# Block solve in layer 1: unit columns added by DVE instead of TensorE, merges on nonzero blocks only, new stage order

**Profile.** How to read it: one execution, slowest core, us unless ns; L and a number is a source line. 1 busy time by engine, 2 the same in 40 slices (tenths; PEclk the granted TensorE clock), 3 DMA queues, 4 the chain that set the end, 5 groups by cost and what they waited for, 6 DMA issues and landing times. The chain is left out here.

```text
span 415.2 us, 7986 instructions; the slowest of 8 cores (405.5 to 415.2 us)
## 1 busy us (share of the span) xinstructions
PE 377.0 (91%) x3027; PEld 309.0 (74%) x3027; DVE 237.4 (57%) x464; ACT 239.8 (58%) x500; POOL 257.8 (62%) x224
## 2 busy tenths in 40 slices
PE   3789889999999999999999987949999999898993
PEld 3788787998779977797568637748878887556782
DVE  1575657287744787645453266628555775455534
ACT  3786428953577445864345514577767866446660
POOL 0585859768794799944770831945959854332432
PEclk9999659999999999999999999969999999999998
DMA  7999140300008500390004508997797964000001
GB/s 158 330 299 245 35 124 2 103 2 2 2 0 232 164 2 2 104 276 3 2 2 125 172 8 193 292 303 220 224 267 189 232 111 151 2 0 2 0 2 51
DMA packets 11702, 48.08 MB, mean 116 GB/s; under 512 B 1296, under 2 KB 1808, under 8 KB 9872
## 3 DMA queue, kind: packets, MB, share of 16 engines
q1 hardware_dynamic: 11664, 47.57, 40.9%
HBM read 47.04 MB, written 0.52 MB: 115 GB/s over the span
## 5 line engine op out<-in xcount | busy, mean ns | idle before, releaser
L523 PE MATMUL bank<-xh,w_high 128*128 128x256 f32 x192 | 63.0, 328 | 4.3 <-POOL w_low L1079 1.7
L523 PE MATMUL bank<-xl,w_high 128*128 128x256 f32 x192 | 56.8, 296 | 0.0
L523 PE MATMUL bank<-xh,w_low 128*128 128x256 f32 x192 | 56.7, 295 | 0.0
L1079 POOL TENSOR_TENSOR w_low<-wp,w_high 128x512 fp32r<-128x512 f32 x32 | 40.4, 1280 | 18.8 <-ACT w_high L801 18.8
L1579 POOL TENSOR_TENSOR rot<-rot 128x1024 f32<-128x1024 f32 (+1 forms) x16 | 29.4, 1845 | 34.3 <-DVE rot L1494 34.3
L523 PEld LDWEIGHTS bank<-xh,w_high 128*128 128x128 f32 x192 | 38.9, 203 | 5.8 <-issue 4.0
L523 PEld LDWEIGHTS bank<-xl,w_high 128*128 128x128 f32 x192 | 39.4, 205 | 0.5 <-issue 0.5
L523 PEld LDWEIGHTS bank<-xh,w_low 128*128 128x128 f32 x192 | 39.3, 205 | 0.0
L736 PE MATMUL bank<-wo,at 128*128 128x512 f32 x64 | 33.5, 618 | 0.2 <-DVE at L1043 0.2
L1079 POOL TENSOR_TENSOR w_low<-wz,w_high 128x512 fp32r<-128x512 f32 x16 | 20.3, 1278 | 20.4 <-ACT w_high L801 20.3
L989 DVE CAST tc<-bank 128x128 f16<-128x128 f32 x56 | 16.2, 289 | 21.0 <-PE bank L617 20.2
(11 more groups left out here) (261 smaller groups left out, 1147.1 us busy)
## 6 DMA issues: line engine op xcount, KB each, us to landing
wp<-in_W_qkv SPq DMA_DIRECT2D x8, 512.0 KB, 13.1
wp<-in_W_qkv SPq DMA_DIRECT2D x4, 1024.0 KB, 14.1
wz<-in_W_z SPq DMA_DIRECT2D x4, 1024.0 KB, 9.9
wo<-in_W_out SPq DMA_DIRECT2D x4, 1024.0 KB, 10.1
wkq<-in_w_kc_q SPq DMA_DIRECT2D x4, 768.0 KB, 10.0
wkv<-in_WgT SPq DMA_DIRECT2D x6, 512.0 KB, 7.3
wp<-in_WqT SPq DMA_DIRECT2D x6, 512.0 KB, 7.9
wkv<-in_WuT SPq DMA_DIRECT2D x5, 512.0 KB, 11.3
```

The source lines that it names most:

```text
L523: ins = pe.matmul(bank, w[:, k, :], x[:, k, :], start=(k == 0 and part == 0), stop=(k == DC - 1 and part == 2))
L1079: pool.tensor_tensor(wl[n % RING], raw_tile(n), wh[n % RING].bitcast(F32), ALU.subtract).then_inc(g_wl, 1)
```

**Starting point.**

| what | value |
|---|---|
| median of 3 runs | 416.89 us (416.52 to 417.69) |
| profiled execution, its own time | 417.05 us |
| its span, slowest core (all cores) | 415.2 us (405.5 to 415.2) |
| granted clock, slowest core (all cores) | 0.968 (0.968 to 0.990) |
| busy PE / PEld / DVE / ACT / POOL | 377.0 / 309.0 / 237.4 / 239.8 / 257.8 us |
| busy PE, 80 to 200 us | 119.1 of 120 us |
| PE in 40 to 60 us | 16.64 of 20 us, granted clock 0.60 |
| POOL masks (`mask`), line 1115 | 24 operations, 27.2 us busy, 1158 ns each |
| DVE copy of a `jac` step, line 989 | 56 operations, 289 ns each |
| PE waits in layer 1 for that copy | 3.1 us in 8 waits, the longest 0.4 us |

**Computes.**

```python
def step(S, inp):
    qt, kt, vt, gt, bt = inp
    S = S * jnp.exp(gt)[..., None, None]
    v_adj = (vt - jnp.einsum('bhk,bhkv->bhv', kt, S)) * bt[..., None]
    S = S + kt[..., None] * v_adj[..., None, :]
    o = jnp.einsum('bhk,bhkv->bhv', qt, S)
    return (S, o)
...
_, o = lax.scan(step, S0, (qs, ks, vs, gs, bs))
...
x = _layernorm(x + _L0_attn_ref(...))
x = _layernorm(x + _L0_xattn_ref(...))
x = _layernorm(x + _L0_ffn_ref(...))
```

**Modification.** The mask of the level from 32 to 64 and that of the level from 64 to 128 become one mask, so `mask` has two levels of its own and POOL runs 16 of its operations for 24. In steps 0 to 13 of `jac` the product of the identity goes, and DVE adds the unit columns while it moves the bank to `tc`; the last step keeps the product. At the second and third merge only blocks that aren't zero are computed: 32x32 and 64x64 products that write parts of partitions and banks, and the results are copied to their places in T and its transpose, so that nothing is added and no product of the identity is needed there. `LAYER_1` is another order of the same stages, less the four masks (`mask` .3). First the list's head and the core of the code:

```diff
-PACK16 = (("ident16", (P,)), ("never16", (HG, P)), ("masks16", (4, P)), ("unit16", (2 * HG, BLK)),
+PACK16 = (("ident16", (P,)), ("never16", (HG, P)), ("masks16", (3, P)), ("unit16", (2 * HG, BLK)),
     for n in (32, 64, 128):
         masks.append(up & (i // n == t // n) & (i // (n // 2) != t // (n // 2)))
+    masks = masks[:2] + [masks[2] | masks[3]]
     c["masks16"] = np.stack([-m.astype(np.float16) for m in masks], axis=1)
...
-gate.0.0 pj.0.0.0 gate.0.1 tap.0.0 pj.0.0.1 gate.0.2 pj.0.1.0 conv.0.0.1 pj.0.1.1 split.2 conv.0.0.2 conv.0.0.3
-conv.0.1.1 gate.0.3 pj.0.2.0 pj.0.2.1 split.3 tap.0.1 gate.0.4 pj.0.3.0 pj.0.3.1 pj.0.4.0 conv.0.1.2 conv.0.1.3
...
+gate.0.0 gate.0.1 gate.0.2 conv.0.0.1 conv.0.0.2 conv.0.0.3 tap.0.0 split.2 conv.0.1.1 split.3 conv.0.1.2 pj.0.0.0
+tap.0.1 conv.0.1.3 conv.0.2.1 conv.0.2.2 pj.0.0.1 pj.0.1.0 pj.0.1.1 conv.0.2.3 gate.0.3 gate.0.4 conv.0.3.1 tap.0.2
+conv.0.3.2 split.4 pj.0.2.0 split.5 conv.0.3.3 conv.0.4.1 tap.0.3 pj.0.2.1 conv.0.4.2 pj.0.3.0 silu.0.0 pj.0.3.1
...
-        mneg = [sb(f"mneg{n}", [P, 2, HG, P], F16) for n in range(4)]
+        mneg = [sb(f"mneg{n}", [P, 2, HG, P], F16) for n in range(3)]
...
+        merged = {0: (), 1: [(slice(s, s + 32), slice(s + 32, s + 64)) for s in (0, 64)], 2: [(slice(0, 64), slice(64, P))]}
...
-                    pe.matmul(FC[:, 0:2 * HG * BLK], ident16, unit16.rearrange("p h t -> p (h t)"),
-                              start=True, stop=True, skip_group_check=True)
+                    last = n == JAC - 1
+                    if last:
+                        pe.matmul(FC[:, 0:2 * HG * BLK], ident16, unit16.rearrange("p h t -> p (h t)"),
+                                  start=True, stop=True, skip_group_check=True)
                     for u in range(2 * HG):
                         ins = pe.matmul(FC[:, u * BLK:(u + 1) * BLK], mneg[0][:, u // HG, u % HG, :],
                                         unit16[:, u, :] if n == 0 else tc[:, u, :],
-                                        start=False, stop=True, skip_group_check=True)
+                                        start=not last, stop=True, skip_group_check=last)
                     ins.then_inc(p_j, 1)
 
                 def turn(f, q):
                     ins.then_inc(p_tt, 1)
 
                 def lev_y(f, q, l):
+                    pe.wait_ge(g_mask, f * 4 + (2, 4, 4)[l])
+                    if l == 0:
+                        pe.wait_ge(d_tt, f + 1)
+                        pe.wait_ge(d_a, f * 2 + 2)
+                        pe.wait_ge(d_tb, f * 2 + 2)
+                    if l == 1:
+                        for s, n in ((d_T, 2 * f + 1), (a_T, f + 1), (d_TT, 3 * f + 1), (a_TT, 3 * f + 1)):
+                            pe.wait_ge(s, n)
+                    if l == 2:
+                        for s, n in ((d_T, 2 * f + 2), (d_TT, 3 * f + 2), (a_TT, 3 * f + 2)):
+                            pe.wait_ge(s, n)
                     for c in range(2):
-                        pe.wait_ge(g_mask, f * 6 + 2 * l + 2)
-                        if l == 0:
-                            pe.wait_ge(d_tt, f + 1)
-                            pe.wait_ge(d_a, f * 2 + 2)
-                        else:
-                            pe.wait_ge((d_T, a_T)[c], f * 2 + l)
-                            if c == 0:
-                                pe.wait_ge(d_TT, f * 3 + l)
+                        bk = (FA, FB)[c]
                         for h in range(HG):
-                            ins = pe.matmul((FA, FB)[c][:, h * P:(h + 1) * P], mneg[l + 1][:, c, h, :], tf[:, c, h, :],
-                                            start=True, stop=True)
+                            if l == 0:
+                                ins = pe.matmul(bk[:, h * P:(h + 1) * P], mneg[1][:, c, h, :], tf[:, c, h, :],
+                                                start=True, stop=True)
+                            for a, b in merged[l]:
+                                w = b.stop - b.start
+                                ins = pe.matmul(bk[b, h * w:(h + 1) * w], mneg[2][a, c, h, b], tf[a, c, h, a],
+                                                start=True, stop=True)
                         ins.then_inc(p_y, 1)
 
                 def lev_t(f, q, l):
-                    for c in range(2):
-                        pe.wait_ge((d_y, a_y)[c], f * 3 + l + 1)
-                        if l:
-                            pe.wait_ge((d_TT, a_TT)[c], f * 3 + l)
-                        else:
-                            pe.wait_ge(d_tb, f * 2 + 2)
-                        if c == 0 and l:
-                            pe.wait_ge(a_TT, f * 3 + l)
-                        if l < 2:
+                    if l == 0:
+                        for c in range(2):
+                            pe.wait_ge((d_y, a_y)[c], f * 3 + 1)
                             bk = (FC, FB)[c]
                             if c:
                                 pe.matmul(bk, ident16, tf[:, c].rearrange("p h t -> p (h t)"),
                                                 start=(c == 0), stop=True, skip_group_check=(c > 0))
                             ins.then_inc(p_T, 1)
                             if c == 1:
-                                pe.wait_ge(d_T, f * 2 + l + 1)
-                        bk = (FA, FC)[c]
-                        if c:
-                            pe.matmul(bk, ident16, tt[q][:, c].rearrange("p h t -> p (h t)"),
-                                      start=True, stop=True, skip_group_check=True)
-                        for h in range(HG):
-                            ins = pe.matmul(bk[:, h * P:(h + 1) * P], yl[:, c, h, :], tt[q][:, c, h, :],
-                                            start=(c == 0), stop=True, skip_group_check=(c > 0))
-                        ins.then_inc(p_TT, 1)
+                                pe.wait_ge(d_T, f * 2 + 1)
+                            bk = (FA, FC)[c]
+                            if c:
+                                pe.matmul(bk, ident16, tt[q][:, c].rearrange("p h t -> p (h t)"),
+                                          start=True, stop=True, skip_group_check=True)
+                            for h in range(HG):
+                                ins = pe.matmul(bk[:, h * P:(h + 1) * P], yl[:, c, h, :], tt[q][:, c, h, :],
+                                                start=(c == 0), stop=True, skip_group_check=(c > 0))
+                            ins.then_inc(p_TT, 1)
+                    if l == 1:
+                        pe.wait_ge(d_y, f * 3 + 2)
+                        pe.wait_ge(a_y, f * 3 + 2)
+                        a, b = merged[1][0]
+                        for c in range(2):
+                            for h in range(HG):
+                                n = c * HG + h
+                                ins = pe.matmul(FC[b, n * 32:(n + 1) * 32], tt[q][b, c, h, b], yl[b, c, h, 0:32],
+                                                start=True, stop=True)
+                        ins.then_inc(p_T, 1)
+                        for bk, (a, b) in ((FB, merged[1][1]), (FA, merged[1][0])):
+                            for c in range(2):
+                                for h in range(HG):
+                                    n = c * HG + h
+                                    ins = pe.matmul(bk[a, n * 32:(n + 1) * 32], yl[b, c, h, 0:32], tt[q][b, c, h, b],
+                                                    start=True, stop=True)
+                            ins.then_inc(p_TT, 1)
+                    if l == 2:
+                        a, b = merged[2][0]
+                        for c in range(2):
+                            pe.wait_ge((d_y, a_y)[c], f * 3 + 3)
+                            for h in range(HG):
+                                ins = pe.matmul((FA, FC)[c][a, h * 64:(h + 1) * 64], yl[b, c, h, 0:64], tt[q][b, c, h, b],
+                                                start=True, stop=True)
+                            ins.then_inc(p_TT, 1)
 
...
                 def lev_y(f, q, l):
                     act.wait_ge(p_y, f * 6 + 2 * l + 2)
-                    act.activation(flat(yl[:, 1]), FB, ACT.Copy).then_inc(a_y, 1)
+                    if l == 0:
+                        act.activation(flat(yl[:, 1]), FB, ACT.Copy).then_inc(a_y, 1)
+                    else:
+                        w = 32 * l
+                        rows = slice(0, P) if l == 1 else slice(64, P)
+                        act.activation(yl[rows, 1, :, 0:w], FB[rows, 0:HG * w].rearrange("p (h t) -> p h t", t=w),
+                                       ACT.Copy).then_inc(a_y, 1)
 
                 def lev_t(f, q, l):
-                    if l < 2:
-                        act.wait_ge(p_T, f * 4 + 2 * l + 2)
+                    if l == 0:
+                        act.wait_ge(p_T, f * 3 + 2)
                         act.activation(flat(tf[:, 1]), FB, ACT.Copy).then_inc(a_T, 1)
-                    act.wait_ge(p_TT, f * 6 + 2 * l + 2)
 ```

(98 more changed lines are left out.)

**Outcome.** The kernel now needs 0.75% less time.

| | before | changed |
|---|---|---|
| median of 5 runs each | 416.52 us (415.51 to 417.69) | 413.53 us (412.41 to 414.64) |
| ratio, 95% interval | | 0.9925 (0.9897 to 0.9953) |
| span of the slowest core, profiled | 415.2 us | 411.8 us |
| mean span of the 8 cores, profiled | 411.3 us | 408.4 us |
| busy PE / DVE / ACT / POOL | 377.0 / 237.4 / 239.8 / 257.8 | 371.8 / 233.1 / 234.8 / 248.6 |

The kernel is 3.0 us faster; 10 us were forecast, and the range began at 396 us and held the time.

What follows compares the result with a forecast made beforehand. TensorE was taken to bound layer 1. The terms 5 us (identity products in `jac`) + 3 us (merge identity products) + 2 us (smaller tiles) made 10 us, most of it on the path: 407 us, range 396 to 415.

Steps and rivals of the forecast that it cites:

- TensorE bounds layer 1.: Layer 1, 80 to 100 us: TensorE is busy for all 20.00 us, DVE for 14.98 and POOL for 16.70.
- 56 identity products in the block iteration: Steps of `jac`: 56 of 60 identity products go, 13.4 us at most, 2.8 us by pipe occupation; 5 us taken.
- DVE's add costs the same as its copy: Steps of `jac`: DVE's add replaces a copy of the same size, with the same duration expected.
- Merges: Layer 1's merges: 12 512-column identity products go, 3 us taken; 40 whole-tile products per group become 56 small, 2 us.
- the joint waits for both chunks: Merges, before each level: waiting for both chunks on both engines gives part of the 10 us back; no separate size.
- The new order should fill those gaps.: Layer 1's stage list: projections should fill the gaps in the merges' chain of short products and copies; no size given.
- The POOL masks: POOL in layer 1: eight masks of 1158 ns go, 9.3 us, off the path while TensorE is full; `w_low` comes sooner.
- The way to the other side: Layer 1: TensorE idles about 3 us more per group and a second lowered-clock stretch appears, 419 us; chance of slower 0.07.

**Why the prediction was wrong.**

Direction and range were right, the size was not: 10 us were forecast and 3.0 us came (416.52 to 413.53 us).

**Main cause.** The forecast counted the identity products of the block iteration at nearly twice the time that they had held TensorE, and it counted the work taken out of the merges as time although they are chains of product and copy that did not get shorter. The start of the new stage list, which it took as harmless, then gave back about 2 us. At full clock, from the copy of the first keys to the end of layer 1's norm, the kernel went from 211.09 to 206.64 us. Of these 4.45 us the unit columns moved to DVE gave 2.74, the small merges with the joined mask, added to them in the old order, 1.05, and the new order on top 0.66, where 10 us were forecast. The first keys themselves came 2.0 us later (29.98 to 31.97 us in the mean of the cores). With four entries of the list's start put back to their former places in the order, and nothing else, they came at 29.46 us, three runs gave 408.75, 410.35 and 414.6 us, and the mean span of the cores fell from 408.4 to 405.3 us.

**"TensorE bounds layer 1."** Right for the projections, where it is busy for 20.00 of 20 us before and 19.91 after. Wrong for the merges. There it is full only as long as its own work covers the waits for DVE and ACT. Once that work shrank, waits of 0.78 and 0.91 us appeared in one group's merges (in the old order).

**56 identity products in the block iteration, taken as 5 us.** Mis-sized: with only this moved to DVE the stretch took 208.35 us for 211.09, which is 2.74 us or 49 ns a product, and that kernel took 413.73 us. The timeline had said 0.05 us, thus 2.8 us; the step that failed was adding 2 us on top, for a latency that the first of the other products would then show. It hardly did: the eight products of a step took 0.35 us with the identity product ahead of them and 0.36 without, and the step as a whole went from 0.26 to 0.22 us. A product between other products cost the distance to the next start here, and nothing of the rest of its 239 ns. The Trainium skill's page "TensorE: Matmul & The Clock Gate", section "Back-to-back issue gap", gives for an isolated product 2.5 ns plus a column per 2.4 GHz cycle, an estimate of 56 ns for 128 columns and of 3.1 us for the 56, and about 81 ns for one in a sustained stream of weight loads and products, which would make 4.5 us. The trace agrees with the first, with 0.05 us to the next start and whole tiles 57 ns apart, and the measured 49 ns decide. That DVE's add costs the same as its copy was right: 288 and 289 ns.

**Merges, taken as 3 us for identity products and 2 us for smaller tiles.** More work went than thought, and less time. The small products were priced at 45 ns and the whole tiles at 76. In the traces whole tiles start 57 ns apart (8 in 0.62 us with 218 ns for the last), 64x64 ones 31 ns (8 in 0.41 us with 194 ns), 32x32 ones 12.5 ns where they alternate between two parts of the array (16 in 0.36 us with 173 ns) and about 19 ns in the other 24 of a group (24 from 162.30 to 162.90 us). The 512-column identity products held TensorE for 0.22 us each until the next start (one at 159.02 us, the next product at 159.24), 2.6 us for the twelve. So a group's upper two levels held TensorE for 40 x 57 ns + 3 x 0.22 us = 2.9 us before and for 16 x 12.5 + 24 x 19 + 16 x 31 ns = 1.15 us now; four groups lose about 7 us of work. Yet the small merges and the joined mask, added in the old order to the kernel with the moved columns, took the stretch only from 208.35 to 207.3 us, 1.05 us. From its transposes to the solve behind them, group 2 took 11.35 us with whole tiles and 11.46 with small ones. The forecast named the joint waits for both chunks as something that gives "part" back. One of them is the 0.78 us above; how much of the loss is theirs, and how much the chain's own copies, no run took apart.

**"The new order should fill those gaps."** It does so in the merges, and this was worth more than its 0.7 us at full clock (207.3 to 206.6): in the old order the emptier merges of group 2 also brought the lower clock on six of eight cores (0.51 in 160 to 165 us on one), and the merges without the moved columns made the kernel slower, 417.8 to 420.7 us. In the changed kernel no core has a lowered clock from 70 to 235 us. With the old code, though, the new order made the kernel 6 us slower (422.47 and 423.52 us), so it fits only the shorter code. And in the opening the new list puts TensorE's wait for ACT ahead of the projection of tile 2, which then begins at 19.36 us for 16.91 us, and ACT's next weight splits behind that tile's tap. TensorE was busy for 1.66 of the 3.50 us before 20 us, and from there its clock was 0.55 for 3.5 us; with the entries put back it was busy for 3.02 us and the clock stayed at 1.00. Part 1 of the same page of the Trainium skill has the array at 1.2 GHz by default and after it has been idle. The level agrees, with 0.55 and 0.51 close to the half; here TensorE had been idle only in part.

**The POOL masks, called off the path.** Nothing contradicts it: POOL's busy time fell by 9.2 us, and on the slowest core TensorE waited for its low parts in the opening alone. The forecast had them come sooner there; they did not, the wait being 2.9 us before and 3.8 us changed in the mean of the 8 cores. No run took the masks apart.

**The way to the other side** (idle TensorE in the merges and a further stretch of lowered clock, 419 us) is what happened in part. With the merges changed alone the kernel took 417.8 to 420.7 us. In the old order with all of the code it took the gain of the merges (415.16 and 414.3 us, against 413.73 with the moved columns only). In the changed kernel the lower clock came near 20 us instead, and was too short to eat the whole gain.

**What to carry to other kernels.**

Price a removed instruction by the distance between the starts of its neighbours in the timeline, and ask of each removed one whether it was filler in a dependent chain: there the copies between the products set the time, and an emptier TensorE brought waits and the lower clock. Shorter code and a new stage order have to be tried both together and apart, since the order alone cost 6 us here and the merges alone 2 us, while both with the moved columns gained 3. Read the first 30 us of a rewritten order line by line: four entries in another place delayed the first keys by 2.5 us, more than half of the 4.45 us that all of the new code and order brought behind them.
